# A DLRM tower on one core: the last group's eleventh small table is picked by one-hot products instead of gathered

## The chip, the cores and the metric

The kernel runs on one core of a Trainium2 chip. The metric is the device time of one launch in microseconds (us), lower is better. The five engines of the core have a queue each: TensorE (PE, its weight loads shown as PEld), VectorE (DVE), ScalarE (ACT), GpSimd (POOL) and SyncE (SP). They work side by side and wait for each other on semaphores.

## The reference, cut to what matters

For each of 2048 samples, one row is looked up in each of 26 tables; the rows and the dense features are multiplied pairwise, and the products go through three dense layers. Thirteen of the tables have 1000 rows, the others 1250 to 125000; a row is 128 float32 numbers.

```python
def _L0_rec_ref(dense_features, sparse_values):
    sd = jnp.einsum('bfd,bd->bf', sparse_values, dense_features)
    ss = jnp.einsum('bfd,bgd->bfg', sparse_values, sparse_values)
    iu, ju = jnp.triu_indices(F, k=1)
    pairs = ss[:, iu, ju]
    return jnp.concatenate([dense_features, sd, pairs], axis=1)
e = jnp.stack([tbl_0[ids[:, 0]], ..., tbl_25[ids[:, 25]]], axis=1)
z = _L0_rec_ref(r_dense_features, e)
h = jnp.concatenate([z, r_dense_features], axis=1)
h = jnp.maximum(h @ W_top1 + b_top1, 0.0)
h = jnp.maximum(h @ W_top2 + b_top2, 0.0)
y = h @ W_top3
```

## The kernel before

The batch goes in 8 groups (`NGROUP`) of 256 samples, each of two tiles of 128: group g has the tiles 2g and 2g+1, so that the last group, 7 (`LAST`), has the tiles 14 and 15. Lines are those of the kernel before.

**Two ways to look up a row.** Ten of the tables with 1000 rows (`PICKED`, L58) lie in SBUF all the time, split into a high and a low part (`table_hi`, `table_lo`). DVE turns the ids of 256 samples into one-hot columns (`make_onehot`, L765: eight comparisons), and PE multiplies: `pick(g, k)` (L451) is 16 matmuls, 8 chunks of the vocabulary by two parts, with the sum in half of a PSUM bank E0 or E1. ACT copies two such results at once into `ET` (`copy_picked`, L638). The one-hots go round in a ring of three (`RING`); the ids come as rows, broadcast to all partitions by SP (`load_rows`, L366) into a ring of six (`ROWRING`).

The other sixteen tables (`GATHERED`, L59) are gathered: POOL issues one indirect DMA per tile and table (L441), 32 per group, in order of the tables, into a ring `E` of three tiles. A tile's 17 slots (dense and 16 tables) are transposed on PE in five units (`TRUNS`, L97): four slots each in units 0 to 3, the last table alone in unit 4. `transpose_rows` (L467) waits for the gathers of one unit; ACT and DVE copy the result to `ET` (DVE the units 1 and 3 of a group's second tile, L776).

**What follows.** `gram` (L483) makes all pair products of a group from `ET`, ACT copies them to `shared`, they are written to HBM (`squares`) and read back as `zT` with the pairs on the partitions (`read_pairs`, L317). Layer 1 takes `zT` in a high part (ACT, L685) and a low part (DVE, L803), layers 2 and 3 follow.

**The order of the work** is written out by hand and runs one group ahead: while group g is in its layers, PE picks and transposes for g+1. For g = 6 PE's row from L600 on is: pick(7,0), gram units 4 to 7, pick(7,1), the dense part of layer 1, pick(7,2) to pick(7,5), the transposes of tile 14 (L609), pick(7,6) and pick(7,7), layer 1 with the high and then the low part of `zT`, pick(7,8), layer 2, pick(7,9), then the first two transposes of tile 15 (L593). DVE makes the one-hots 5 to 9 for group 7 in a row (L799), then `zT_lo`, then its share of layer 1's and 2's ends (L831 to L855). The last group has no successor; at its end PE repeats matmuls that nobody reads (`keep_busy`, L515) while its squares go to HBM and back. `bank_of` and the list `USES` (L141) say which use of a PSUM bank follows which; the waits on banks are counted from them.

## Time and profile before

| what | value |
|---|---|
| median of 3 runs | 359.25 us (358.45 to 359.28) |
| the profiled execution, device time | 361.49 us |
| its span in the profile | 359.6 us |
| PE busy in the span | 328.8 us, 91% |
| POOL busy | 253.7 us, 71% |
| DVE busy | 268.9 us, 75% |
| ACT busy | 140.5 us, 39% |

The profile's times come from the one profiled execution. All points of time in it count from the start of the span. The difference between its device time and its span, 1.89 us, lies around the span. The chain of waits is followed back from the last instruction, at each step to what released it; "issue" is time for which the profile shows no releaser.

### The profile page before, as it was taken

To read this page: it belongs to the slowest core of one execution; us is meant where nothing else is said; L and a number is where in the kernel's file an instruction comes from. 1 tells how busy PE (TensorE), PEld (TensorE's weight loads), DVE (VectorE), ACT (ScalarE), POOL (GpSimd) and SP (SyncE) were. 2 spreads that over 40 slices of the span, in tenths; PEclk is the share of its full clock that TensorE was granted. 3 is DMA by queue.
4 is the path that set the end of the run, shared out by engine and by line. 5 is a ranking of instruction groups with operands and counts; after the bars stand their busy time and mean duration, and the time that the engine had idled before them with its cause. 6 is when DMAs were issued, how large, how long until landed. Compare 5 with 4: busy or idle time off the path is not lost.

```text
span 359.6 us, 10493 instructions
## 1 busy us (share of the span) xinstructions
PE 328.8 (91%) x4256; PEld 317.1 (88%) x4256; DVE 268.9 (75%) x763; ACT 140.5 (39%) x238; POOL 253.7 (71%) x266
## 2 busy tenths in 40 slices
PE   0486678999999999999999999999999999899996
PEld 0485568999999999999999999999999989899895
DVE  4789899797689786898679768979679767953113
ACT  1345445242533344153525253243515253524402
POOL 5777777777777777777777777777777777776210
PEclk9999899999999999999999999999999999999999
DMA  6999675675455444544366935473367845422320
GB/s 137 263 260 291 221 115 127 179 124 111 88 149 127 103 111 98 166 103 122 80 172 119 111 104 139 133 120 97 83 168 110 125 86 159 109 53 53 84 48 0
DMA packets 42807, 45.38 MB, mean 126 GB/s; under 512 B 22721, under 2 KB 35735, under 8 KB 42759
## 3 DMA queue, kind: packets, MB, share of 16 engines
q1 hardware_dynamic: 29109, 22.93, 31.3%
q0 software_dynamic: 8384, 16.87, 18.3%
q10 hardware_dynamic: 5266, 4.90, 4.5%
q8 instruction: 34, 0.56, 0.6%
q14 instruction: 14, 0.11, 0.1%
HBM read 38.47 MB, written 6.20 MB: 124 GB/s over the span
## 4 chain that ended last, share of the span: by engine, by line
PE 48%; POOL 24%; issue 10%; DVE 8%; DMA 6%; ACT 2%; SPq 1%; ACTq 0%; DVEq 0%
POOL E L441 24%; PE bank_E L461 23%; PE bank_G L498 9%; DVE onehot L772 5%; PE bank_H L530 4%; DMA shared<-in_tbl 3%; PE bank_T L480 3%; PE bank_G L552 2%; PE bank_H L536 2%; DVE table_lo L871 2%; PE bank_H L512 2%; PE bank_G L560 1%; DMA rows<-in_rows 1%; PE bank_H L480 1%; DMA E<-in_tbl,idx 1%
## 5 line engine op out<-in xcount | busy, mean ns | idle before, releaser
L441 POOL DMA_INDIRECT E<-in_tbl,idx x256 | 249.9, 976 | 80.7 <-issue 76.9
L772 DVE TENSOR_SCALAR onehot<-rows,vid 128x256 fp32r<-128x256 int32 x640 | 199.6, 385 | 23.6 <-PE bank_E L461 19.8
L461 PE MATMUL bank_E<-onehot,table_hi 128*128 128x256 f32 x640 | 161.5, 291 | 24.6 <-DVE table_lo L871 24.0
L461 PE MATMUL bank_E<-onehot,table_lo 128*128 128x256 f32 x640 | 158.6, 286 | 0.0
L461 PEld LDWEIGHTS bank_E<-onehot,table_hi 128*128 128x128 f32 x640 | 125.1, 196 | 26.0 <-DVE table_lo L871 25.6
L461 PEld LDWEIGHTS bank_E<-onehot,table_lo 128*128 128x128 f32 x640 | 125.2, 196 | 0.4 <-issue 0.4
L644 ACT ACTIVATE ET<-bank_E 128x512 f32<-128x512 f32 x40 | 32.9, 822 | 99.2 <-PE bank_E L461 99.2
L498 PEld LDWEIGHTS bank_G<-ET 128*54 128x54 f32 x2048 | 53.6, 130 | 7.9 <-issue 6.0
L498 PE MATMUL bank_G<-ET 128*54 128x54 f32 x2048 | 56.5, 214 | 2.2 <-DVE ET L779 1.9
L661 ACT ACTIVATE shared<-bank_G 119x432 f32<-119x432 f32 x64 | 34.0, 532 | 33.8 <-PE bank_G L498 28.0
L827 DVE TENSOR_SCALAR bank_H<-bank_H,b_sb 128x256 f32<-128x256 f32 x32 | 13.3, 486 | 21.0 <-PE bank_H L536 21.0
L530 PE MATMUL bank_H<-zT_hi,w1p_hi 128*128 128x256 f32 (+1 forms) x96 | 23.0, 281 | 0.4 <-ACT zT_hi L690 0.4
L530 PE MATMUL bank_H<-zT_hi,w1p_lo 128*128 128x256 f32 (+1 forms) x96 | 22.9, 280 | 0.0
L779 DVE COPY ET<-bank_T 128x512 f32<-128x512 f32 x8 | 5.5, 691 | 22.5 <-PE bank_T L480 22.5
L480 PE MATMUL bank_T<-ident,E 128*128 128x128 f32 x128 | 20.1, 280 | 0.9 <-DMA E<-in_tbl,idx 0.9
L635 ACT ACTIVATE ET<-bank_T 128x512 f32<-128x512 f32 (+1 forms) x32 | 19.0, 628 | 2.6 <-PE bank_T L480 2.2
L530 PEld LDWEIGHTS bank_H<-zT_hi,w1p_hi 128*128 128x128 f32 (+1 forms) x96 | 18.1, 188 | 0.5 <-issue 0.5
L530 PEld LDWEIGHTS bank_H<-zT_hi,w1p_lo 128*128 128x128 f32 (+1 forms) x96 | 18.2, 189 | 0.0
L552 PE MATMUL bank_G<-h1T_hi,w_hi 128*128 128x256 f32 x64 | 15.6, 283 | 0.4 <-issue 0.3
L480 PEld LDWEIGHTS bank_T<-ident,E 128*128 128x128 f32 x128 | 14.1, 140 | 2.1 <-DMA E<-in_tbl,idx 1.1
L698 ACT ACTIVATE h1T_hi<-bank_H,b_sb 128x256 fp32r<-128x256 f32 x16 | 6.7, 471 | 22.9 <-PE bank_H L536 22.9
L552 PE MATMUL bank_G<-h1T_hi,w_lo 128*128 128x256 f32 x64 | 15.4, 281 | 0.0
(61 smaller groups left out, 290.0 us busy)
## 6 DMA issues: line engine op xcount, KB each, us to landing
rows<-in_rows SPq DMA_DIRECT2D x80, 128.0 KB, 7.3
shared<-in_tbl SPq DMA_DIRECT2D x10, 512.0 KB, 6.6
E<-in_tbl,idx POOLq DMA_INDIRECT x256
squares<-shared ACTq DMA_DIRECT2D x14, 189.0 KB
squares<-shared SPq DMA_DIRECT2D x14, 189.0 KB
zT<-squares SPq DMA_DIRECT2D x56, 26.0 KB
dense<-in_dense SPq DMA_DIRECT2D x8, 128.0 KB
E<-in_w1p ACTq DMA_DIRECT2D x1, 768.0 KB, 8.2
```

Source lines behind the costliest of these rows:

```text
L441: pool.indirect_dma_start(out=E[:, tile % ETILES, table, :], out_offset=None, in_=gathered_tables[table], in_offset=bass.IndirectOffsetOnA ...
L461: last = nc.tensor.matmul(bank[bank_of(("PICK", g, unit))][:, half * GROUP:(half + 1) * GROUP], part[:, k, c * D:(c + 1) * D], onehot[:, n ...
L480: last = nc.tensor.transpose(bank[b][:, k * P:(k + 1) * P], src, ident[:, :])
L498: last = nc.tensor.matmul(bank[b][r0:r0 + PROWS, k * PROWS:(k + 1) * PROWS], pair, pair, start=True, stop=True, tile_position=(0, r0))
L512: nc.tensor.matmul(l1_out(m), w[:, m * P:(m + 1) * P], x[:, :], start=(m % 2 == 0 and n == 0), stop=False)
L530: nc.tensor.matmul(l1_out(m), w[0:n, c, m * P:(m + 1) * P], zT_hi[0:n, c, :], start=False, stop=False)
L552: nc.tensor.matmul(bank[bank_of(("L2", g, u))][:, 0:GROUP], w[:, c, u * P:(u + 1) * P], h1T_hi[:, c, :], start=(c == 0 and w is w2_hi), st ...
L635: nc.scalar.activation(et_slots(u), t_rows(g, u), ACT.Copy).then_inc(bank_empty[bank_of(("T", g, u))], 1)
L644: nc.scalar.activation(ET[:, :, :, s:s + n], bank[b][:, 0:n * GROUP].rearrange("d (f j p) -> d p j f", f=n, j=NJ), ACT.Copy).then_inc(bank ...
L661: nc.scalar.activation(out, bank[b][0:ROWS, 0:UNIT_P * PROWS].rearrange("m (k c) -> m c k", k=UNIT_P), ACT.Copy).then_inc(bank_empty[b], 1)
L772: last = nc.vector.tensor_scalar(onehot[:, n % RING, c, :], rows_sb[n % ROWRING][:, :], vid[:, c:c + 1], None, op0=ALU.is_equal)
L827: last = nc.vector.tensor_scalar(l1_out(m), l1_out(m), b1_sb[:, m:m + 1], 0.0, op0=ALU.add, op1=ALU.max)
```

## The change

The table 23, the eleventh of those with 1000 rows, goes to the last place of `GATHERED` (it was the fourteenth of the sixteen; the tables 24 and 25 move up by one). For the groups 0 to 6 it is still gathered. For group 7 POOL leaves its gather out in both tiles, PE leaves out unit 4 of both tiles' transposes, and the row comes from an eleventh pick, pick(7,10).

Its 512 KB come by one DMA of SP into the `E` buffer of tile 13, behind group 6's pair reads and ahead of the last row loads. ACT makes its high part behind pick(7,7)'s copy, over `table_hi` of the first picked table, whose last pick is then done; DVE makes the low part and the eleventh one-hot behind its second h1 low part of group 6; PE picks behind pick(7,9), into bank E0; ACT copies the result, half a bank, into slot 16 of `ET`.

```diff
+EXTRA = [f for f in range(NF) if VOCAB[f] == SMALL][NX]
+GATHERED = [f for f in range(NF) if f not in PICKED and f != EXTRA] + [EXTRA]
...
+def turned(g, t):
+    return range(NT * t, NT * (t + 1) - (g == LAST))
...
+    extra_raw = E[:, (TILES * LAST - 1) % ETILES, 0:VC, :].rearrange("p a b -> p (a b)")
...
                     read_pairs(sync, g, sync_reads(g))
+                    if g + 1 == LAST:
+                        wait_full(sync, "T", g, 2 * NT - 1)
+                        sync.dma_start(extra_raw, gathered_extra.rearrange("(p c) d -> p (c d)", c=VC)
+                                       ).then_inc(extra_loaded, 16)
...
-                    for run, (s, n) in enumerate(TRUNS):
+                    for run, (s, n) in enumerate(TRUNS[:len(turned(g, t))]):
...
+                if k == NX:
+                    pe.wait_ge(extra_lo_ready, 1)
...
-                            part[:, k, c * D:(c + 1) * D], onehot[:, n % RING, c, :],
+                            part[:, k % NX, c * D:(c + 1) * D], onehot[:, n % RING, c, :],
...
-                        wait_copied(pe, "PICK", g, range(NPU))
+                        wait_copied(pe, "PICK", g, range(NPU + (g == LAST)))
...
-                    transpose_rows(g + 1, range(NT))
+                    transpose_rows(g + 1, turned(g + 1, 0))
...
                     pick(g + 1, 9)
+                    if g + 1 == LAST:
+                        pick(LAST, NX)
...
                     copy_picked(g + 1, 3)
+                    if g + 1 == LAST:
+                        act.wait_ge(extra_loaded, 16)
+                        act.wait_ge(onehot_used, picked(LAST, 0))
+                        nc.scalar.activation(table_hi[:, 0, :], extra_raw, ACT.Copy).then_inc(extra_hi_ready, 1)
...
                     copy_picked(g + 1, 4)
+                    if g + 1 == LAST:
+                        copy_picked(LAST, NPU)
...
                     make_onehot(g + 2, 0)
+                elif more:
+                    dve.wait_ge(extra_hi_ready, 1)
+                    nc.vector.tensor_tensor(table_lo[:, 0, :], extra_raw, table_hi[:, 0, :].bitcast(F32),
+                                            op=ALU.subtract).then_inc(extra_lo_ready, 1)
+                    make_onehot(LAST, NX)
```

Where the instructions stand, at three places. First PE at the transposes of tile 14 (bank_T and bank_G, from `E`); the rows that follow are pick(7,6). Before, L480 is the transpose and L461 the pick:

```order
L480 MATMUL bank_T<-ident,dense 128x128
L480 MATMUL bank_T<-ident,E 128x128 x7
L480 MATMUL bank_G<-ident,E 128x128 x8
L480 MATMUL bank_T<-ident,E 128x128
L461 MATMUL bank_E<-onehot,table_hi 128x256
```

After, where these lines are L504 and L485:

```order
L504 MATMUL bank_T<-ident,dense 128x128
L504 MATMUL bank_T<-ident,E 128x128 x7
L504 MATMUL bank_G<-ident,E 128x128 x8
L485 MATMUL bank_E<-onehot,table_hi 128x256
```

The single transpose of unit 4 is gone, and pick(7,6) follows unit 3 at once.

Second DVE from `zT_lo` of group 6 to the first copy of group 7's transposes. Before:

```order
L803 TENSOR_TENSOR zT_lo<-zT,zT_hi 128x768
L827 TENSOR_SCALAR bank_H<-bank_H,b_sb 128x256 x4
L820 TENSOR_TENSOR h1T_lo<-bank_H,h1T_hi 128x512 x2
L845 TENSOR_SCALAR shared<-shared,w_sb 128x256
L849 TENSOR_SCALAR shared<-bank_G,b_sb 128x256
L854 SCALAR_TENSOR_TENSOR shared<-shared,w_sb 128x256
L779 COPY ET<-bank_H 128x128x4
```

After:

```order
L836 TENSOR_TENSOR zT_lo<-zT,zT_hi 128x768
L860 TENSOR_SCALAR bank_H<-bank_H,b_sb 128x256 x4
L853 TENSOR_TENSOR h1T_lo<-bank_H,h1T_hi 128x512 x2
L877 TENSOR_TENSOR table_lo<-E,table_hi 128x1024
L805 TENSOR_SCALAR onehot<-rows,vid 128x256 x8
L883 TENSOR_SCALAR shared<-shared,w_sb 128x256
L887 TENSOR_SCALAR shared<-bank_G,b_sb 128x256
L892 SCALAR_TENSOR_TENSOR shared<-shared,w_sb 128x256
L812 COPY ET<-bank_H 128x128x4
```

One subtraction over 1024 columns and eight comparisons stand ahead of the three instructions that end layer 2.

Third SP's queue behind the pair reads of group 6 (the last of them is the row with 13x4x64). Before:

```order
L328 DMA zT<-squares 26x4x64 x2
L328 DMA zT<-squares 13x4x64
L371 DMA rows<-in_rows 128x256
L287 DMA last_squares<-shared 28x864 x4
```

After:

```order
L343 DMA zT<-squares 26x4x64 x2
L343 DMA zT<-squares 13x4x64
L435 DMA E<-in_tbl 128x1024
L386 DMA rows<-in_rows 128x256 x2
L302 DMA last_squares<-shared 28x864 x4
```

The table's load stands ahead of the row load of pick(7,9), and the row load of pick(7,10) is new.

## Rows read from the trace of the kernel before

**Rows 1.** The page: busy time by engine, then PE by fortieths of the span.

```profile
PE 328.8 (91%) x4256; PEld 317.1 (88%) x4256; DVE 268.9 (75%) x763; ACT 140.5 (39%) x238; POOL 253.7 (71%) x266
...
PE   0486678999999999999999999999999999899996
```

**Rows 2.** Waits of POOL, whole span: us in total, times, longest.

```profile
POOL E L441 <- issue: 76.9, 252, 0.3
```

**Rows 3.** The chain of waits, 308 to 322 us: start, us, what.

```profile
308.80 0.94 POOL E L441
...
310.05 3.23 DMA E<-in_tbl,idx
...
313.64 3.84 PE bank_E L461 x32
317.49 2.82 PE bank_H L530 x24
```

**Rows 4.** Timeline of PE, tiles 12 and 14: start, us, what, [idle before].

```profile
272.77 0.27 PE L480 MATMUL bank_T<-ident,E 128*128 128x128 f32 x1
272.83 0.36 PE L461 MATMUL bank_E<-onehot,table_hi 128*128 128x256 f32 x1
...
311.75 0.66 PE L480 MATMUL bank_G<-ident,E 128*128 128x128 f32 x4
313.32 0.33 PE L480 MATMUL bank_T<-ident,E 128*128 128x128 f32 x1 [0.91 <-DMA E<-in_tbl,idx]
313.42 0.36 PE L461 MATMUL bank_E<-onehot,table_hi 128*128 128x256 f32 x1
```

**Rows 5.** Timeline of DVE, prologue and groups 5 and 6.

```profile
47.21 1.27 DVE L871 TENSOR_TENSOR table_lo<-shared,table_hi 128x1024 fp32r<-128x1024 f32 x1
...
282.89 1.29 DVE L820 TENSOR_TENSOR h1T_lo<-bank_H,h1T_hi 128x512 fp32r<-128x512 f32 x2
284.10 2.60 DVE L772 TENSOR_SCALAR onehot<-rows,vid 128x256 fp32r<-128x256 int32 x8
...
304.82 10.05 DVE L772 TENSOR_SCALAR onehot<-rows,vid 128x256 fp32r<-128x256 int32 x32 [0.97 <-PE bank_E L461]
...
318.07 0.94 DVE L803 TENSOR_TENSOR zT_lo<-zT,zT_hi 128x768 fp32r<-128x768 f32 x1
...
323.47 1.29 DVE L820 TENSOR_TENSOR h1T_lo<-bank_H,h1T_hi 128x512 fp32r<-128x512 f32 x2
```

**Rows 6.** Timeline of PE, from pick(7,9)'s end to gram's second half.

```profile
328.23 0.27 PE L480 MATMUL bank_H<-ident,dense 128*128 128x128 f32 x1
...
334.28 0.27 PE L480 MATMUL bank_H<-ident,E 128*128 128x128 f32 x1
335.43 3.44 PE L498 MATMUL bank_G<-ET 128*54 128x54 f32 x128 [0.88 <-DVE ET L779]
```

**Rows 7.** Timeline of SP's queue: the row load of pick(7,9).

```profile
311.15 0.36 SPq L371 DMA_DIRECT2D rows<-in_rows  x1
```

**Rows 8.** The chain of waits, prologue: a table's load, issue to landing.

```profile
27.86 10.41 DMA shared<-in_tbl
```

**Rows 9.** Line 371 alone, issued at 28.23, behind that table: time to landing.

```profile
DMA to landing us min/median/max: 10.4/10.4/10.4
```

**Rows 10.** DMA issues of 512 KB each: KB, median us to landing.

```profile
shared<-in_tbl SPq DMA_DIRECT2D x10, 512.0 KB, 6.6
...
shared<-in_w SPq DMA_DIRECT2D x1, 512.0 KB, 3.7
```

**Rows 11.** Line 378 alone, the ten table loads of the prologue.

```profile
DMA to landing us min/median/max: 5.3/6.6/10.4
```

**Rows 12.** Timeline of ACT: a table's high part; the first work behind pick(7,7)'s copy.

```profile
40.46 1.06 ACT L737 ACTIVATE table_hi<-shared 128x1024 fp32r<-128x1024 f32 x1 [1.10 <-DMA shared<-in_tbl]
...
321.06 0.84 ACT L698 ACTIVATE h1T_hi<-bank_H,b_sb 128x256 fp32r<-128x256 f32 x2 [2.70 <-PE bank_H L536]
```

**Rows 13.** Timeline of POOL: the last gather of tile 15.

```profile
330.15 0.95 POOL L441 DMA_INDIRECT E<-in_tbl,idx  x1 [0.30 <-issue]
```

More of the change, by code:

```diff
@@ L58 @@
 PICKED = [f for f in range(NF) if VOCAB[f] == SMALL][:NX]
-GATHERED = [f for f in range(NF) if f not in PICKED]
+EXTRA = [f for f in range(NF) if VOCAB[f] == SMALL][NX]
+GATHERED = [f for f in range(NF) if f not in PICKED and f != EXTRA] + [EXTRA]
 NG = len(GATHERED)
@@ L127, in group_uses @@
     more = g + 1 < NGROUP
+    full = NT if more else NT - 1
     out = uses("T", [NT, NT + 1])
@@ L130, in group_uses @@
     out += uses("G", [0, 1]) + uses("T", [NT + 2]) + uses("G", [2, 3])
-    out += uses("T", [NT + 3, NT + 4])
+    out += uses("T", range(NT + 3, NT + full))
     out += uses("PICK", [0], g + 1) if more else []
@@ L134, in group_uses @@
     if more:
-        out += uses("PICK", [1, 2], g + 1) + uses("T", range(NT), g + 1) + uses("PICK", [3], g + 1)
+        out += uses("PICK", [1, 2], g + 1) + uses("T", turned(g + 1, 0), g + 1) + uses("PICK", [3], g + 1)
     out += uses("L2", [0, 1])
-    out += uses("PICK", [4], g + 1) if more else []
+    out += uses("PICK", [4] if g + 1 < LAST else [4, NPU], g + 1) if more else []
     return out if more else out + uses("L3", [0])
@@ L642, in copy_picked @@
                 act.wait_ge(onehot_used, picked(g, ks[-1]))
-                s, n = NG + 1 + ks[0], len(ks)
+                s, n = (NG + 1 + ks[0] if unit < NPU else NG), len(ks)
                 nc.scalar.activation(ET[:, :, :, s:s + n],
@@ L943 @@
         host[f"tbl_{f}"] = np.ascontiguousarray(inputs[f"tbl_{f}"])
-    for f in PICKED:
+    for f in PICKED + [EXTRA]:
         padded = np.zeros((VP * VC, D), np.float32)
```

22 lines of the change are left out of this document (15 added, 7 removed).

## The prediction

> **What bounds the kernel now.** I read the page first, then the waits of POOL, then the chain of waits from its end backwards, and then the timelines of PE and DVE around the places that the chain names. PE is busy in 91% of the span, and nine tenths or more in nearly every slice from the seventh to the 38th [rows 1]. So two engines are near their limit. PE is the one. The other is POOL: its row shows 71% busy, but its only lasting idle time is 0.3 us behind each of its gathers, 252 times with nobody to wait for [rows 2]. It is a clock that gives one gather every 1.25 us (308.80, 310.05: [rows 3]) from start to end, whatever the others do: 32 gathers x 1.25 = 40.1 us per group. PE's period is 39.3 us: the lone transpose of tile 12 stands at 272.77, and the same one of tile 14 would without its wait stand one period later, at about 312.1 [rows 4]. So POOL falls behind PE by about 0.8 us per group, and the chain shows where it shows at last: the gather issued at 310.05, tile 14's last, lands 3.23 us later, and PE has waited 0.91 us for it [rows 3, 4]. Beyond that point the chain is PE's again up to the grams, then the round trip through HBM. Everything that the change touches lies between 305 and 335 us.
>
> **Part 1: one gather less in tile 14.** Unit 4 is gone; pick(7,6) now follows unit 3. Unit 3's four transposes start at 311.75, and a group of four takes 0.66 where one takes 0.33, a step of 0.11 us; so they are through at 312.19, and the pick starts 0.06 later, as it does behind the lone transpose of tile 12 (272.77 to 272.83) [rows 4]: 312.25 instead of 313.42, which is -1.17 us. Unit 3's last gather keeps its place in POOL's row (the one at 308.80), so it comes no sooner than before. The gain cannot be above one gather's step and one transpose, 1.25 + 0.11 = 1.36, and it is the transpose alone, 0.11, if PE does not really wait there. I take 1.17. Is pick(7,6) itself ready? The 32 comparisons from 304.82 on are the one-hots 5 to 8; the seventh is done three quarters of 10.05 us later, at 312.36, and pick(7,7) wants it at 314.2 only, so yes [rows 5].
>
> **Part 2: one gather less in each tile of the rest.** Tile 15's last gather goes out at 330.15 [rows 13]; with tile 14's landing time of 3.23 it is there at 333.4, and PE comes to it at 334.28 [rows 6]. It is not waited for, and 2.5 us sooner buys nothing. Unit 4's transpose there stands beside DVE's copy of unit 3, for which PE waits 0.88 us [rows 6]: it is hidden too, 0.
>
> **Part 3: the eleventh pick.** 16 matmuls, half of the 32 of pick(7,6) and pick(7,7) that take 3.84 us: 1.92 [rows 3]. PE has nothing idle between 313.4 and 334.4 that it could fill, so the whole of it is on the path: +1.92. Its copy on ACT is half as long as the others and runs beside the eight transposes and the layer 3 matmul that stand between the pick and the first gram: 0. The gram's new wait is met then.
>
> **Part 4: DVE has to make it ready.** The low part of the table and the one-hot stand behind h1T_lo, which starts at 323.47 and hands over after 1.21 (282.89 to 284.10 in group 5). The low part is 1.27 less an overlap of 0.08, as that between these two rows, so 1.19; a one-hot is 2.51 (a quarter of 10.05) to 2.60 [rows 5]. 323.47 + 1.21 + 1.19 + 2.51 to 2.60 = 328.38 to 328.47. Without a wait PE would start the pick where it now starts the dense transpose, at 328.23 [rows 6]. Both move together with part 1. Wait of PE: 0.15 to 0.24, and some hundredths for the signal: I take +0.22, from 0 (a quick one-hot) to 0.5. Behind it on DVE are queued the three small instructions that end layer 2. Each is as wide as a comparison, which takes 0.31, so they are about 1 us in all, or 1.5 at most with PSUM as a source; layer 3 asks for the last one after the pick and eight transposes, 1.92 + 8 x 0.11 = 2.8 us behind the one-hot, so they stay covered. POOL's gathers go on meanwhile, as they did in group 5.
>
> **Part 5: SP's queue.** The 512 KB table is issued at 311.15, where the row load of pick(7,9) stood [rows 7], and that row load 0.37 later, behind it. In the prologue a table issued at 27.86 landed 10.41 us later, at 38.27, and the row load issued behind it at 28.23 landed after 10.4, at 38.6, 0.4 behind the large one [rows 8, 9]. Here the one-hot of pick(7,9) can start once DVE has done the one before, at 304.82 + 10.05 = 314.87 [rows 5]. If the table takes 3.7 us, as the same size did when less else ran [rows 10], the row is there at 311.15 + 3.7 + 0.4 = 315.25, the one-hot ends at 317.7, and zT_lo, behind it on DVE with 0.94, at 318.6 [rows 5]. PE asks for zT_lo at the end of the high part of layer 1, 317.49 + 2.82 - 1.17 = 319.14 [rows 3]: nothing lost, 0.5 to spare. With the prologue's shortest table, 5.3 us [rows 11], it all comes 1.6 later, at 320.2, and PE stands for 1.05 us. The transfers around 311 us are fewer than in the prologue, so I stay near the lower end: +0.2, from 0 to 1.05. The new row load, of pick(7,10), has until 325 us. ACT's high part, 1.06 us, falls into the 2.70 us in which it waited for layer 1, provided the table is there by about 318.8 [rows 12]; 311.15 + 6.6, the median of all ten, is 317.75, so this is 0.
>
> The Trainium skill speaks on this place ("DMA: Bandwidth & Descriptors", section on queues, rings and completion order): a DMA of SP is spread over one ring on each of the 16 DMA engines, and on each "descriptors are consumed in ring order". By that rule the row load cannot pass the table, and the trace agrees (38.27 and 38.6). If it could pass, part 5 would be 0 and the sum 0.2 lower.
>
> **The sum.** -1.17 + 0 + 1.92 + 0.22 + 0.20 = +1.17 us. Against the profiled execution: 361.49 + 1.17 = 362.66. That execution took 2.24 us more than the median of the runs; I find no reason that this would fall on the stretch changed, and put the same sum on the median: 359.25 + 1.17 = 360.4 us, 0.33% more. A measurement of this kernel can tell about 0.3%, 1.08 us, from no change, so the forecast stands almost on that line, and the terms that I am unsure of are mostly such as can grow.
>
> **The rivals.**
> *The rows come late.* The table's load goes as in the prologue, 5.3 us or more, zT_lo becomes what layer 1 waits for: 1.05 in place of 0.2 gives +2.0, 361.3; at 6.6 us it is 362.6. For it: the same queue has just taken eleven pair reads of small pieces. Against it: traffic at that time is lower than in the prologue, and the row load came in time before.
> *The gather was no bound.* PE's 0.91 us of waiting is the small difference of two long rows; where POOL is a little quicker than in the profile, or its landing, part 1 gives 0.11 only. Then -0.11 + 1.92 + 0.22 = +2.03, with zT_lo no longer pressed: 361.3. Against it: POOL's step is the same to a hundredth from start to end.
> *The pick fills a hole (the other side).* PE would wait for tile 15's last gather too, were it to land more than 0.9 us later than tile 14's did. Then in the kernel before PE stands at unit 4 of tile 15, and the eleventh pick is paid out of that wait, since 2.5 us fewer gathers come before unit 3. Each tenth above 0.9 takes a tenth off the sum: at 2.1 us over it the sum is no change, and from 3.1 us over it is -1.1, 358.1. The trace has 0.9 of slack there and no wait at all, so this is unlikely.
>
> **How the numbers follow.** Forecast 0.62, with sums from +0.6 to +1.7; 0.35 of it lies above the line of 1.08 and 0.27 below. Late rows 0.15, all above the line. No bound at the gather 0.10, above. The hole 0.13, of which 0.08 is no change and 0.05 is faster. So slower 0.60, no change 0.35, faster 0.05. The range that holds 8 in 10 goes from 359.3 (+0.05: half of the hole's cases left out) to 361.8 (+2.55: rows late with a table of about 5.8 us; beyond it are the slowest tables).
>
> **What would show it.** 254 gathers in place of 256. No wait of 0.91 at tile 14, and pick(7,6) about 1.2 us sooner than 313.42. 648 pick matmuls of each part in place of 640. A short idle of PE, 0.1 to 0.5, before the last pick, released by DVE's one-hot. zT_lo ending between 318.5 and 319.5; an idle of PE before the low part of layer 1 released by it is the late row. The dense transpose of tile 15 at about 329.4 instead of 328.23, and all that follows later by the same amount. I am wrong if that point moves by less than 0.8 or more than 1.7 us, or if something behind it moves on its own.

## The result, and the profile after

| | kernel before | changed kernel |
|---|---|---|
| median, us (4 executions each, beside each other) | 359.14 (358.45 to 359.28) | 363.78 (362.37 to 365.77) |
| ratio | | 1.0101 [1.0052, 1.0151] |
| the profiled execution: device time, span | 361.49, 359.6 | 365.17, 363.3 |

The changed kernel is slower, by more than forecast: 4.64 us by the medians. The ratio with its 95% interval is an estimate of its own and not the quotient of the medians; by it the difference is 3.6 us, from 1.9 to 5.4. The four executions fall into two pairs, 362.4 twice and 365.2 and 365.8. Later timings of the same two kernels (below) give 362.1 and 362.2 against 360.35, so that the four hold more of the long kind than is usual: above 364 us are two of these four, and two of the 25 later ones.

The page shows that the change does what it says: 254 gathers in place of 256, and 4270 matmuls in place of 4256 [rows 1], the 16 of the eleventh pick less two transposes.

```profile
PE 331.4 (91%) x4270; PEld 319.5 (88%) x4270; DVE 272.3 (75%) x772; ACT 141.8 (39%) x238; POOL 250.5 (69%) x264
...
L463 POOL DMA_INDIRECT E<-in_tbl,idx x254 | 246.6, 971 | 79.7 <-issue 76.3
```

The timeline of PE (start, us, what, [idle before]) in group 0 and at tile 14 answers to [rows 4]:

```profile
80.88 0.39 PE L554 MATMUL bank_H<-zT_hi,w1p_hi 128*128 128x256 f32 x1 [0.91 <-ACT zT_hi L711]
...
311.07 0.27 PE L504 MATMUL bank_T<-ident,dense 128*128 128x128 f32 x1
311.18 0.93 PE L504 MATMUL bank_T<-ident,E 128*128 128x128 f32 x7
311.94 1.04 PE L504 MATMUL bank_G<-ident,E 128*128 128x128 f32 x8
312.74 0.36 PE L485 MATMUL bank_E<-onehot,table_hi 128*128 128x256 f32 x1
```

Tile 14 has no wait left. The chain of waits (start, us, what) from there to tile 15 answers to [rows 3]:

```profile
311.37 0.68 DVE onehot L805 x2
312.05 6.23 DMA rows<-in_rows
...
318.30 2.63 DVE onehot L805 x8
320.93 0.94 DVE zT_lo L836
...
321.90 1.70 PE bank_H L560 x12
323.60 1.92 PE bank_E L485 x16
...
328.35 3.84 PE bank_E L485 x32
332.19 0.87 PE bank_H L504 x8
```

A new link stands in it, the 6.23 us of a row load. It is the load of pick(7,9), issued behind the table in SP's queue, as this timeline shows:

```profile
306.73 4.88 SPq L343 DMA_DIRECT2D zT<-squares  x11
311.64 0.36 SPq L435 DMA_DIRECT2D E<-in_tbl  x1
312.05 2.05 SPq L386 DMA_DIRECT2D rows<-in_rows  x2
```

The table itself is not slow. The DMA issues of this profile give it 4.1 us from issue to landing, so it is there at 315.7, and the row load, issued 0.41 us behind it, lands at 318.27, 2.5 us after the table:

```profile
E<-in_tbl SPq DMA_DIRECT2D x1, 512.0 KB, 4.1
```

DVE waits for it, and PE for DVE; the last pick's one-hot is in time (timelines of DVE, and of PE):

```profile
318.30 2.63 DVE L805 TENSOR_SCALAR onehot<-rows,vid 128x256 fp32r<-128x256 int32 x8 [2.62 <-DMA rows<-in_rows]
...
327.68 2.18 DVE L805 TENSOR_SCALAR onehot<-rows,vid 128x256 fp32r<-128x256 int32 x8
```

```profile
321.90 1.70 PE L560 MATMUL bank_H<-zT_lo,w1p_hi 128*128 128x256 f32 x12 [2.28 <-DVE zT_lo L836]
```

I count from the dense transpose of tile 14 to that of tile 15, "the stretch" from here on. Its ends are the first transposes of tile 14 and 15 in PE's timeline, and all that the change touches lies in it.

| piece | before | after | difference |
|---|---|---|---|
| start to dense transpose of tile 14 | 310.31 | 311.07 | +0.76 |
| to pick(7,6) | 3.11 | 1.67 | -1.44 |
| to the low part of layer 1 | 6.89 | 9.16 | +2.27 |
| the low part | 1.43 | 1.70 | +0.27 |
| to the end of pick(7,9) or pick(7,10), the stretch's end | 6.49 | 8.42 | +1.93 |
| from there to the end of the span | 31.37 | 31.28 | -0.09 |

The sum is +3.7 us. I don't count the first row to the change: PE waits 0.91 us in group 0 for `zT_hi`, behind writes of the squares that took 8.20 us, and the point of tile 14 lies anywhere from 308.25 to 311.07 in the 20 profiles of this study, whatever the kernel. The stretch, 17.92 before and 20.95 after, is what I put down to the change: +3.03 where I had forecast +1.17. `zT_lo` ended at 321.85, not between 318.5 and 319.5, and the dense transpose of tile 15 moved by 3.79 us, outside the 0.8 to 1.7 that I had given as the sign of being right.

### The profile page after: what moved, and what is told of

It is laid out like the page before. It is cut to its first block, busy times and chain, and to the rows that moved or that the text cites. A ratio compares the mean times of both kernels' runs of the same rounds, so it can differ in the third digit from the quotient of the medians.

```text
span 363.3 us, 10531 instructions
## 1 busy us (share of the span) xinstructions
PE 331.4 (91%) x4270; PEld 319.5 (88%) x4270; DVE 272.3 (75%) x772; ACT 141.8 (39%) x238; POOL 250.5 (69%) x264
## 4 chain that ended last, share of the span: by engine, by line
PE 73%; DVE 13%; DMA 7%; ACT 2%; SPq 2%; issue 1%; ACTq 1%; DVEq 0%
PE bank_E L485 34%; PE bank_G L522 14%; DVE onehot L805 10%; PE bank_H L554 6%; PE bank_G L576 4%; PE bank_T L504 4%; PE bank_H L560 3%; PE bank_H L536 2%; DVE table_lo L909 2%; DMA squares<-shared 2%; PE bank_G L584 2%; PE bank_H L504 2%; DMA rows<-in_rows 2%; DMA ident<-in_ident 1%; PE bank_G L504 1%
## 5 line engine op out<-in xcount | busy, mean ns | idle before, releaser
L463 POOL DMA_INDIRECT E<-in_tbl,idx x254 | 246.6, 971 | 79.7 <-issue 76.3
L805 DVE TENSOR_SCALAR onehot<-rows,vid 128x256 fp32r<-128x256 int32 x648 | 202.2, 385 | 27.6 <-PE bank_E L485 19.1
L485 PE MATMUL bank_E<-onehot,table_hi 128*128 128x256 f32 x648 | 163.6, 291 | 24.1 <-DVE table_lo L909 23.8
L485 PE MATMUL bank_E<-onehot,table_lo 128*128 128x256 f32 x648 | 160.8, 287 | 0.0
L485 PEld LDWEIGHTS bank_E<-onehot,table_hi 128*128 128x128 f32 x648 | 126.7, 196 | 25.7 <-DVE table_lo L909 25.3
L485 PEld LDWEIGHTS bank_E<-onehot,table_lo 128*128 128x128 f32 x648 | 126.9, 196 | 0.2 <-issue 0.2
L670 ACT ACTIVATE ET<-bank_E 128x512 f32<-128x512 f32 (+1 forms) x41 | 33.5, 817 | 100.1 <-PE bank_E L485 97.1
L504 PE MATMUL bank_T<-ident,E 128*128 128x128 f32 x127 | 19.8, 280 | 0.0
L317 POOL DMA_DIRECT2D zT<-last_squares x6 | 3.6, 614 | 17.8 <-DMA last_squares<-shared 17.8
```

Source lines behind the costliest of these rows:

```text
L463: pool.indirect_dma_start(out=E[:, tile % ETILES, table, :], out_offset=None, in_=gathered_tables[table], in_offset=bass.IndirectOffsetOnA ...
L485: last = nc.tensor.matmul(bank[bank_of(("PICK", g, unit))][:, half * GROUP:(half + 1) * GROUP], part[:, k % NX, c * D:(c + 1) * D], onehot ...
L504: last = nc.tensor.transpose(bank[b][:, k * P:(k + 1) * P], src, ident[:, :])
L670: nc.scalar.activation(ET[:, :, :, s:s + n], bank[b][:, 0:n * GROUP].rearrange("d (f j p) -> d p j f", f=n, j=NJ), ACT.Copy).then_inc(bank ...
L805: last = nc.vector.tensor_scalar(onehot[:, n % RING, c, :], rows_sb[n % ROWRING][:, :], vid[:, c:c + 1], None, op0=ALU.is_equal)
```

## The experiments

Each kernel was timed 12 times (a1 13, e11 6 times) beside the kernel before on the same chip, in five batches on three chips: e1 to e4 (median of the kernel before 359.96), b0 and e6 to e8 (360.34), a1, e5, e9 and e10 (360.35), a2 and e11 to e13 (360.35), e14 and e15 (360.28). The first two rows of the table are the four executions of the result. "PE waits" is what its timeline marks as idle within the stretch. "No wait" in the column before it means that DVE did not wait for the row; where the profile gives the landing all the same, it is added.

| run | median us | ratio | stretch us | row load of pick(7,9): issue to landing us | PE waits us |
|---|---|---|---|---|---|
| before | 359.14 | | 17.92 | | gather 0.91 |
| after | 363.78 | 1.0101 | 20.95 | 6.2 | `zT_lo` 2.28 |
| a1_after_again | 362.14 | 1.0038 [1.0017, 1.0059] | 23.10 | 6.8 | `zT_lo` 2.93 |
| a2_after_third | 362.21 | 1.0040 [1.0013, 1.0066] | 18.90 | 4.1 | none marked |
| e4_no_extra | 359.92 | 0.9997 [0.9980, 1.0015] | 16.70 | 4.3 | none marked |
| e3_load_only | 361.35 | 1.0033 [1.0011, 1.0055] | 18.20 | 5.0 | `zT_lo` 1.17 |
| e1_rows_first | 361.41 | 1.0049 [1.0029, 1.0069] | 18.66 | 4.1 | none marked |
| e12_rows_first_2 | 361.65 | 1.0028 [0.9999, 1.0056] | 19.99 | 5.8 | `zT_lo` 1.25 |
| e7_rows_ahead_reads | 361.29 | 1.0030 [1.0013, 1.0046] | 18.66 | no wait | none marked |
| e13_rows_ahead_2 | 361.35 | 1.0020 [0.9991, 1.0048] | 18.74 | no wait | none marked |
| e2_table_early | 363.38 | 1.0089 [1.0066, 1.0113] | 20.17 | 4.8 | `zT_lo` 1.25 |
| e6_act_queue | 362.09 | 1.0057 [1.0030, 1.0085] | 19.57 | 5.2 | `zT_lo` 0.65 |
| e8_half_table | 361.89 | 1.0032 [1.0001, 1.0062] | 20.38 | 5.4 | `zT_lo` 1.46 |
| e11_double_load | 365.58 | 1.0132 [1.0085, 1.0179] | 21.13 | 6.1 | `zT_lo` 2.22 |
| e5_pick_first | 359.93 | 0.9985 [0.9964, 1.0005] | 17.30 | 3.2 | `zT_lo` 0.44 |
| e15_pick_first_2 | 359.91 | 0.9992 [0.9974, 1.0009] | 18.51 | no wait | gather 1.70 |
| e9_unit3_early | 361.07 | 1.0014 [0.9993, 1.0034] | 17.82 | no wait, 3.0 | gather 0.99 |
| e10_both | 360.41 | 0.9998 [0.9979, 1.0017] | 16.73 | no wait, 3.6 | none |
| e14_pick_and_rows | 360.73 | 1.0012 [0.9988, 1.0036] | 16.58 | no wait | behind it |

The timeline leaves PE's shortest waits unmarked. They show in the starts of the matmuls, which are 0.12 us apart while PE runs without a wait. In a2 there are two such places (timeline of PE), ahead of the low part of layer 1 and ahead of the last pick:

```profile
318.96 0.28 PE L554 MATMUL bank_H<-zT_hi,w1p_lo 95*128 95x256 f32 x1
319.23 1.70 PE L560 MATMUL bank_H<-zT_lo,w1p_hi 128*128 128x256 f32 x12
...
327.31 0.28 PE L485 MATMUL bank_E<-onehot,table_lo 128*128 128x256 f32 x1
327.58 0.39 PE L485 MATMUL bank_E<-onehot,table_hi 128*128 128x256 f32 x1
327.80 0.28 PE L485 MATMUL bank_E<-onehot,table_lo 128*128 128x256 f32 x1
```

At the second place the steps are 0.27 and 0.22 in place of 0.12 twice, 0.25 us lost; the one-hot ended 0.06 us before 327.58. At the first it is 0.15, and 0.10 more because the twelve matmuls then have 1.53 to the next start where they have 1.43 without a wait, again 0.25. With these the rows of the stretch add up. e4 lost 0.20 at the low part; without that the removal alone has 16.50. Unit 4's transpose adds 0.11 and the eleventh pick 1.92. The wait for the last pick's one-hot adds 0.25 in eight of the eleven profiles that have the pick, nothing in the first profile and in a1, and less than 0.1 in e12. Waits for the gather or for `zT_lo` come on top; the latter cost 0.25 to 0.3 more than the mark says (2.55 for the 2.28 of the first profile). So e1, e7 and e13 are 16.50 + 1.92 + 0.25 = 18.67 (18.66, 18.66 and 18.74 measured), a2 is 18.67 + 0.25 = 18.92 (18.90), the first profile 16.50 + 1.92 + 2.55 = 20.97 (20.95), and the kernel before is 16.61 with 1.31 at tile 14, 0.91 of it marked. What remains is to tell which of it shows in timed runs, and why.

### Both kernels again

The kernel before once more, to see whether the wait at tile 14 is always there, and the changed kernel twice, unchanged.

> The kernel before, unchanged, for a second profile of it. If the wait of 0.91 us for tile 14's last gather is there in most executions, it is seen again (0.5 us or more). If it depends on the prologue, where gathers of 1.2 to 2 us length and the DMA traffic differ between executions, it may be absent, and PE goes straight through the lone transpose as in e3, whose gathers are those of before.

> The changed kernel, unchanged, timed beside the other kernels and the kernel before on one chip, with more runs than the four of the result. If the two costs found so far (1.9 us of picking, about 2 us of waiting for the late row load) are typical: 0.9% to 1.1% above before, and in its profile a wait of PE of 1.5 to 2.5 us before the low part of layer 1. If the row load is as late only in some executions: 0.7% or less, with a wide spread.

> The changed kernel, unchanged, beside the three others of this batch. Queue theory: 0.4% to 1.0% above before, and above both kernels with the rows in front by 0.5 to 2 us. If the late row load is rare: within 0.3 us of them in the median, with a few executions 3 us above.

The kernel before took 360.64 us, with PE waiting 1.20 us at tile 14 for the last gather. The changed kernel came out 0.38% and 0.40% slower by the ratios, about 1.4 us, and 1.8 and 1.9 us slower by the medians. But its two profiled executions differ by 4.2 us in the stretch. In a1 the row load landed latest of all, and there PE also lost clock. The chain of a1, and its windows (stretch, its length, busy share and instructions of PE, PEld, DVE, ACT and POOL, the granted clock, DMA share, GB/s):

```profile
310.70 6.78 DMA rows<-in_rows
...
321.02 2.54 PE bank_H L560 x12
323.56 2.58 PE bank_E L485 x16
```

```profile
320.00:321.00 1.00, 0.00 (x0) 0.00 (x0) 0.96 (x2) 0.00 (x0) 0.71 (x1) 1.00 0.23 61
321.00:322.00 1.00, 0.98 (x6) 0.98 (x7) 0.00 (x0) 0.00 (x0) 0.78 (x1) 0.76 0.02 4
322.00:323.00 1.00, 1.00 (x7) 1.00 (x6) 0.00 (x0) 0.68 (x2) 0.92 (x1) 0.50 0.22 66
...
324.00:325.00 1.00, 1.00 (x6) 1.00 (x6) 1.00 (x4) 0.48 (x1) 0.70 (x2) 0.54 0.10 25
325.00:326.00 1.00, 1.00 (x11) 1.00 (x10) 0.96 (x3) 0.12 (x1) 0.69 (x2) 1.00 0.14 41
```

PE stood still for 2.93 us; then the granted clock went from 1.00 to 0.50, from 2.4 to 1.2 GHz, until about 324.9. The low part took 2.54 in place of 1.70, pick(7,8) 2.58 in place of 1.92, together 1.50 us more. In the first profile of the changed kernel, where PE had stood for 2.28 us, the clock stayed at 1.00. In a2 the row came 4.1 us after its issue, and PE lost 0.25 us before the low part (timeline of DVE; PE's is above):

```profile
315.70 2.55 DVE L805 TENSOR_SCALAR onehot<-rows,vid 128x256 fp32r<-128x256 int32 x8 [0.66 <-DMA rows<-in_rows]
...
325.00 2.52 DVE L805 TENSOR_SCALAR onehot<-rows,vid 128x256 fp32r<-128x256 int32 x8
```

So the same kernel has a row load of 4.1, 6.2 or 6.8 us in this place, and by it 0.25, 2.55 or about 3.2 us of waiting and, once, 1.5 us of clock. The table ahead of it landed 4.0, 4.1 and 4.2 us after its issue in the three: it is the distance from the table to the row that varies, 0.5, 2.5 and 3.0 us. The first profiled execution and a1's, with the long waits, took 365.2 and 365.8 us.

### The removal alone, and the load alone

e4 takes the extra pick, its table and its row load out; slot 16 of group 7 is then not written, and nothing is computed in its place. Against the changed kernel:

```diff
-                        pick(LAST, NX)
...
-                        sync.dma_start(extra_raw, ...).then_inc(extra_loaded, 16)
-                    elif n == NX * NGROUP:
-                        load_rows(LAST, NX)
```

> The changed kernel without the eleventh pick and all that makes it (table load, row load, high and low part, one-hot, copy): the last table's two gathers and transposes for group 7 are left out, so slot 16 of group 7 keeps stale data. It times the removal alone. If the gather of tile 14 was a bound as the trace of before shows (0.91 us wait): 0.9 to 1.3 us faster than before. If PE does not wait there in most executions: 0 to 0.3 us faster.

e3 is the kernel before with the 512 KB load in the changed kernel's place, of data that nobody reads. Against before:

```diff
+                    if g + 1 == LAST:
+                        wait_full(sync, "T", g, 2 * NT - 1)
+                        sync.dma_start(extra_raw, picked_tables[0].rearrange("(p c) d -> p (c d)", c=VC)
+                                       ).then_inc(extra_loaded, 16)
```

> The kernel before with one thing added: a 512 KB table load at the place in SP's queue where the change puts it, into the same buffer, whose content nobody reads. No gather less, no pick more. Queue theory: the row load lands about 6 us after the table's issue, zT_lo at 321.3 instead of 319.0, PE asks for it at 320.3, so 0.8 to 2.3 us slower than before. Rival (the load is harmless; what costs is DVE's and ACT's added work): no change.

The removal alone brings pick(7,6) 1.44 us nearer and shortens the stretch by 1.22 us, yet no gain is measured: 0.9997 [0.9980, 1.0015], from 0.7 us faster to 0.5 slower. The load alone costs 0.33% (0.11% to 0.55%), about 1.2 us, 1.4 by the medians, within the 0.8 to 2.3 expected. Here the table landed after 3.7 us and the row 1.7 us behind it. PE's timeline shows the wait:

```profile
320.13 1.70 PE L544 MATMUL bank_H<-zT_lo,w1p_hi 128*128 128x256 f32 x12 [1.17 <-DVE zT_lo L811]
```

Where does e4's gain go? In its profiled execution the span is 1.2 us shorter than before, while its tile 15 starts 1.96 earlier; 0.76 are lost behind it, where the chain no longer runs on PE but on SP's queue:

```profile
336.36 0.30 SPq L317
...
343.60 0.36 SPq L317
...
344.00 2.11 DMA zT<-last_squares
```

SP issues the reads of the first half of the squares from 336.36 on and, without a break, those of the second half, the last at 343.60. In the kernel before that last transfer starts at 345.51 in the chain; shifted by PE's 1.96 it would be 343.55, so SP adds 0.45, and the transfer 0.28. That is one loss. It is read from one profile: in the second profile of the kernel before, from tile 15 to the end takes 31.60 and not 31.37, and in e4 32.13. It also leaves some 0.5 us of the gain, which the interval of the timing allows. Another account of the missing gain is not excluded: the wait at tile 14 is there in both profiles of the kernel before and in e9, but not in e3, so some of the timed executions may have had none. e14 below shows a second loss.

### The queue: order, size and place of the table's load

e1 and e12 are the same kernel, in two batches: both row loads stand ahead of the table. Against the changed kernel:

```diff
                     read_pairs(sync, g, sync_reads(g))
-                    if g + 1 == LAST:
-                        ... the table's load ...
                 load_next_rows(range(NX * (g + 2) - 1, NX * (g + 3) - 1))
+                if g + 1 == LAST:
+                    ... the table's load ...
```

> The changed kernel with one thing moved: in SP's queue the last two row loads (picks 9 and 10 of group 7) stand ahead of the 512 KB table load instead of behind it. Queue theory (the row load is late because it stands behind the table in the same queue): the one-hot of pick(7,9) no longer waits 2.6 us for its rows, PE's idle of 2.3 us before the low part of layer 1 goes, and the time comes 2 to 2.5 us below the changed kernel, about 1 us above the kernel before. Bandwidth theory (any 512 KB in flight at that time slows the rows, in whatever order): the wait stays at 1.5 us or more and the time within 1 us of the changed kernel.

> The changed kernel with the last two row loads ahead of the table load in SP's queue, again. The pick's 1.92 us less what the missing gather gives: 0.3% to 0.5% above before, no execution near 365.

e7 and e13, again one kernel, have the row loads ahead of the eleven pair reads too:

```diff
                     write_squares(sync, g, (0, 1))
+                    if g + 1 == LAST:
+                        load_next_rows(range(NX * (g + 2) - 1, NX * (g + 3) - 1))
                     read_pairs(sync, g, sync_reads(g))
```

> The changed kernel with the last two row loads moved ahead of group 6's pair reads in SP's queue (their ring places are free by then) and the table load left behind the reads. If what is late are the rows alone: no wait of DVE for rows, no wait of PE before the low part, time as e1 or up to 0.3 us below it, 0.4% to 0.5% above before; the spread of the runs is that of before. If the pair reads, 0.4 to 0.8 us later now, become the late thing, zT_hi is what PE waits for and the time is 0.5 to 1 us above e1.

> The changed kernel with the last two row loads ahead of group 6's pair reads, again: 0.3% to 0.5% above before, the smallest spread of the four, no wait of DVE for rows in its profile.

Both profiles of the latter show no wait for a row: DVE makes five one-hots, 40 comparisons, without a gap (timeline of DVE in e13):

```profile
303.40 12.32 DVE L807 TENSOR_SCALAR onehot<-rows,vid 128x256 fp32r<-128x256 int32 x40 [0.71 <-PE bank_E L487]
```

Their stretches, 18.66 and 18.74, are the removal's 16.50, one pick and the 0.25 us for its one-hot. Their medians are 0.9 and 1.0 us above the kernel before, with intervals of 0.13% to 0.46% and -0.1% to 0.5%. So the pick is what is left once no row is late. Beside a2, in the same batch, e13 is 0.86 us lower (361.35 and 362.21), more than the spread of the twelve executions each explains; e12's 0.56 lies within it. With the rows ahead of the table but behind the pair reads, the row load took 4.1 us in e1 and still 5.8 in e12, where PE waited 1.25: the table in front is not all of it.

e2 has the table issued at 297.23, 14 us sooner, ahead of the writes of the squares:

```diff
                     load_dense(g + 2)
+                if g + 1 == LAST:
+                    ... the table's load ...
                 if g < LAST:
```

> The changed kernel with the table load issued about 11 us earlier, ahead of the writes of group 6's squares in SP's queue. Queue theory: as with the rows first, no wait of PE before the low part of layer 1, about 1 us above the kernel before, provided the squares written behind the table (189 KB each) are not late themselves; if they are, zT_hi comes up to 2 us later and PE waits for that instead. Bandwidth theory: the wait before the low part goes as well, since the load is over by then, so this run alone does not tell the two apart.

Its ratio is 1.0089, above the 1.0038 and 1.0040 of the changed kernel in its later timings, in the wrong direction for "only the order counts". The row load, with no table anywhere near it, took 4.8 us behind the pair reads, and `zT_hi` waited 0.97 us for those reads themselves. Why its median is 363.4 while the profiled stretch is 20.17 is open.

e6 issues the table on ACT's queue, so that nothing large stands in SP's queue:

```diff
                     copy_picked(g + 1, 2)
+                    if g + 1 == LAST:
+                        wait_full(act, "T", g, 2 * NT - 1)
+                        act.dma_start(extra_raw, ...).then_inc(extra_loaded, 16)
```

> The changed kernel with the table load issued by ACT instead of SP, behind ACT's own five pair reads of group 6, at nearly the same moment (about 311 us); the row loads stand on SP's queue right behind its pair reads, with no table ahead. Queue theory: rows land as with the rows first, 4 to 4.5 us after their issue, and the time is that of e1, 0.5% above before. Bandwidth theory: the 512 KB share the 16 DMA engines with the rows whichever queue they are on, the rows land 5.5 us or more after their issue, PE waits 1 us or more before the low part of layer 1, and the time lies near the changed kernel's, 0.9% to 1.0% above before.

SP then issues the two row loads in 0.84 us where it needed 2.05, but the first lands no sooner than 5.2 us, which lies between the two theories (timelines of SP and of DVE):

```profile
311.05 0.84 SPq L386 DMA_DIRECT2D rows<-in_rows  x2
```

```profile
316.31 2.54 DVE L804 TENSOR_SCALAR onehot<-rows,vid 128x256 fp32r<-128x256 int32 x8 [1.20 <-DMA rows<-in_rows]
```

e8 loads half of the table (the other half is stale), e11 loads a second 512 KB behind the first, which nobody reads:

```diff
-                        sync.dma_start(extra_raw, gathered_extra.rearrange("(p c) d -> p (c d)", c=VC)
+                        sync.dma_start(extra_raw[:, 0:VC // 2 * D],
+                                       gathered_extra.rearrange("(p c) d -> p (c d)", c=VC)[:, 0:VC // 2 * D]
                                        ).then_inc(extra_loaded, 16)
```

```diff
                                        ).then_inc(extra_loaded, 16)
+                        sync.dma_start(E[:, (TILES * LAST - 1) % ETILES, VC:2 * VC, :]...,
+                                       picked_tables[0]...).then_inc(second_loaded, 16)
```

> The changed kernel with only half of the table's columns loaded (256 KB; four of the eight chunks of the eleventh pick's table are stale). Queue theory, a table costs the rows its own transfer time: of the 1.8 to 2.2 us that the load added to the rows' landing, half goes; PE's wait before the low part of layer 1 falls from 2.3 to 1.2 us and the time to 0.7% to 0.8% above before. Rival (what costs is one more DMA in the queue, not its bytes): the wait stays at 2 us and the time at 1.0%.

> The changed kernel with a second table load of 512 KB (into the free half of the same buffer, read by nobody) between the first and the row loads. Queue theory: the rows land 1.8 to 2.2 us later again, 8 us or more after the first table's issue; DVE waits 4.5 us or more, PE 4 us or more before the low part of layer 1; 1.8 to 2.5 us above the changed kernel in this batch. If the queue's order is not what makes the rows late: within 0.5 us of the changed kernel.

```profile
315.28 2.35 DVE L806 TENSOR_SCALAR onehot<-rows,vid 128x256 fp32r<-128x256 int32 x8 [2.18 <-DMA rows<-in_rows]
```

```profile
317.65 2.43 DVE L810 TENSOR_SCALAR onehot<-rows,vid 128x256 fp32r<-128x256 int32 x8 [2.81 <-DMA rows<-in_rows]
```

(The first is e8's timeline of DVE, the second e11's.) Doubling the load in the queue costs 3.4 us by the medians, 365.58 against 362.21 in the same batch, more than the 1.8 to 2.5 expected; all six executions lie at 364.7 or above, where four of the 29 of the changed kernel do. But e11's profile is not what the queue theory asked for: the row landed 7.0 us after the first table's issue, not 8 or more, and PE waited 2.22 us, not 4, no more than in the first profile of the changed kernel. So the place is sensitive to what stands there, and where all of the 3.4 us go isn't shown. Halving the load changes little: the table's half landed after 3.1 us, the row 5.4 us after its own issue, and the median is 361.89. The Trainium skill ("DMA: Bandwidth & Descriptors", section "Queues, rings and completion order") has it that on each DMA engine descriptors are consumed in ring order; the pair e13 and a2 agrees with that, and in no profile did the row land before a table issued ahead of it in the same queue. It also says that a copy is split across at most 16 such rings, not always 16, a limit that the prediction left out. It is not the whole cause here, since e6 has the table in another queue and e2 has it 14 us earlier, and the row still takes 5.2 and 4.8 us.

One thing is in all of the kernels with the pick and in none of the others: the second row load, that of pick(7,10), right behind the first. With no table ahead, one row load alone took 3.0, 3.2, 3.6 and 4.3 us (e9, e5, e10, e4), and the first of two 4.1, 4.8, 5.2 and 5.8 (e1, e2, e6, e12). With a table ahead it was 5.0 alone (e3), and 4.1, 6.2 and 6.8 as the first of two (the changed kernel). That the second row load holds up the first is a rival to the queue's order that these rows suggest and no run tried: none differs from another by the second row load alone.

### Can the wait at tile 14 be had for less?

If the 0.91 us at tile 14 were PE's to win, a mere change of order would do it. e5, and e15, which is the same kernel, put pick(7,6) ahead of unit 4. Against before:

```diff
-                    transpose_rows(g + 1, range(NT))
-                    for k in (6, 7):
-                        pick(g + 1, k)
+                    transpose_rows(g + 1, range(NT - 1))
+                    pick(g + 1, 6)
+                    transpose_rows(g + 1, [NT - 1])
+                    pick(g + 1, 7)
```

> The kernel before with one thing moved: in every group pick(g+1,6) stands ahead of the lone transpose of the last gathered table, so that PE has 1.9 us of work while the last gather lands. Nothing is removed. If PE's wait at tile 14 (0.9 to 1.2 us in two of three profiles with sixteen gathers) is there in most timed executions: 0.8 to 1.2 us faster than before, 0.2% to 0.3%. If not, or if something else holds the end then, as the removal alone (e4, no difference) suggests: within 0.15% of before. In its profile no wait of PE for tile 14's gather.

> The kernel before with pick(g+1,6) ahead of the lone transpose, as e5, again. Last time 0.9985 of before (0.9964 to 1.0005). If the gain is real: 0.1% to 0.2% faster again; if it was chance: no difference.

The ratios are 0.9985 and 0.9992, with 1 in both intervals. In e5's profile PE meets no gather. In e15's it waits for the one before the last (timeline of PE, and the chain):

```profile
309.12 0.60 PE L480 MATMUL bank_G<-ident,E 128*128 128x128 f32 x4
311.42 0.66 PE L480 MATMUL bank_G<-ident,E 128*128 128x128 f32 x4 [1.70 <-DMA E<-in_tbl,idx]
```

```profile
306.83 4.55 DMA E<-in_tbl,idx
```

PE and POOL were both 2 us ahead of the first profile's there (308.25 for 310.31 and 306.83 for 308.80). What cost unit 3 its 1.70 us is a landing of 4.55 us, where tile 14's last gather had 3.23: the single landing can decide, too. e9 parts gram's units 2 and 3 in the last group, so that unit 3 of tile 15 is transposed sooner; e10 is e5 and e9 together. e14 is e5 with the row load of pick(g+1,9) ahead of the pair reads in every group.

```diff
+                    gram(g, [2])
+                    transpose_rows(g, [NT + 3])
+                    gram(g, [3])
+                    transpose_rows(g, [NT + 4])
```

```diff
                     write_squares(sync, g, (0, 1))
+                    load_next_rows([NX * (g + 2) - 1])
                     read_pairs(sync, g, sync_reads(g))
```

> The kernel before with one thing moved in the last group: the transposes of unit 3 of tile 15 stand ahead of gram unit 3 instead of behind it, so that DVE copies them while PE multiplies. PE's wait of 0.9 us for that copy (seen in all profiles) goes. If nothing else is late there: 0.8 us faster, 0.2%. If the gathers of tile 15 are then waited for (unit 3's last one lands at about 332, PE now comes at 333.1), or the first half's write to HBM sets the end, as the chain of e4 shows: 0 to 0.3 us.

> The two moves together, in the kernel before. If both waits are real and independent: 1.6 to 2.0 us faster than before, 0.5%. If the removal of the wait at tile 14 is worth nothing in timed executions: 0.2%, as the second alone. If PE, once early, runs into tile 15's last gather (POOL does not move): the second half of the gain is lost and it is 0.2% to 0.3%.

> The kernel before with pick(g+1,6) ahead of the lone transpose of the last gathered table, and the row load of pick(g+1,9) ahead of the pair reads in SP's queue, in every group. Nothing is removed. If the wait at tile 14 is there in most executions and was given back by late rows: 0.8 to 1.3 us faster than before, 0.2% to 0.35%, and 0.3 us or more faster than e15; no wait of DVE for rows in its profile. If the wait is rare in timed executions: within 0.15% of before, and as e15.

None gains. e9 trades DVE's copy for ACT's, which PE awaits nearly as long, 0.69 for 0.88 (its timeline of PE):

```profile
335.17 3.45 PE L498 MATMUL bank_G<-ET 128*54 128x54 f32 x128 [0.69 <-ACT ET L640]
```

e14 is the clearest: the shortest stretch of all, 16.58, and the longest remainder, 34.03. Its chain, its timeline of PE, and one window:

```profile
329.63 3.71 DMA E<-in_tbl,idx
```

```profile
333.38 0.33 PE L481 MATMUL bank_H<-ident,E 128*128 128x128 f32 x1 [1.30 <-DMA E<-in_tbl,idx]
334.23 5.00 PE L499 MATMUL bank_G<-ET 128*54 128x54 f32 x128 [0.51 <-ACT ET L637]
```

```profile
335.00:336.00 1.00, 1.00 (x28) 1.00 (x26) 0.25 (x1) 0.01 (x1) 0.26 (x1) 0.50 0.00 0
```

PE, 2.4 us earlier at tile 15 than in the first profile, while POOL's last gather is only 0.5 earlier (329.63 for 330.15), is now at unit 4 before it lands, waits 1.30 and 0.51 us, and then runs at half clock, so that gram's second half takes 5.00 in place of 3.44 [rows 6]. The gathers' landings are about a microsecond from PE's row, from tile 14 (0.91 late) to the end of tile 15 (0.9 in hand, by the prediction's working). How many of the timed executions lose this is not known; e14's twelve spread over 3.6 us, e15's over 2.0.

## Why the prediction was wrong

The forecast was slower by 1.17 us, and the recorded measurement is slower by 4.64, above the range. The step that failed is part 5's "0.4 behind the large one": the table landed in 4.0 to 4.2 us where I had 3.7, but the row came 0.5, 2.5 and 3.0 us behind it in the three profiles, and `zT_lo` with it. The later timings, +1.8 and +1.9 us by the medians (+1.4 by the ratios), lie 0.2 to 0.7 us above the forecast and, put on 359.25, inside the range; but that is in part luck, since a gain of 1.17 that doesn't show and a late row stand in place of what I added up.

- **Part 1, -1.17.** About right in the trace: pick(7,6) came 1.44 nearer in the first profile and in e4's, above the bound of 1.36, since unit 3 had waited a little too. As a term of the sum it is not borne out: e4 is worth 0 (-0.2% to +0.15%), e5 and e15 are 0.4 us faster by their medians, with 1 in both intervals. The silent step, that what PE wins at tile 14 reaches the end, failed in part. I had worked out that POOL has 0.9 us of slack at tile 15 and no more, and the chain has SP read the squares in a row; I asked neither which of the two would be met when PE came 1.2 us sooner. Nor is POOL the even clock that I called it: single gathers took up to 2 us.
- **Part 2, 0.** Right: from tile 15 to the end it is 31.28 and 31.37.
- **Part 3, +1.92.** Right: the chain has 3.84 for 32 matmuls where it had 1.92, and the stretches add up with it. In time e7 and e13, where no row is late, are about 1.0 us above the kernel before, against a removal worth 0: some of the price of the pick and its one-hot, 2.17, may be paid by the same slack that swallows part 1. This last is argued from the sums, no run shows it alone.
- **Part 4, +0.22.** Right by the mechanism and the size in eight of eleven profiles, a2 among them: 0.25 us. PE would have come for the one-hot 4.76 us after the start of `h1T_lo`, as forecast; it was done after 4.85 in a2 (2.52 for the one-hot), where I had 4.91 to 5.00. In the first profile and in a1 it was done after 4.52, since it took 2.18 and 2.19, and there was no wait.
- **Part 5, +0.20, from 0 to 1.05.** This is the term that failed by size, and the place was the right one. I took a row load at 315.25, from a table of 3.7 us plus 0.4; measured were 318.27, 317.48 and 315.68 in the three profiles of the changed kernel. The marked waits of PE were 2.28 and 2.93, and in a2 a short one; the term was 2.55, 4.7 with the lost clock, and 0.25. The 0.4 came from one pair of loads in the prologue; that the eleven pair reads ahead or the second row load behind make the difference is likely, and not shown. e3 gives the term by itself in time: +1.2 us by its ratio. In the same batch as a2, the kernels with the rows first (e12) and ahead of the reads (e13) are 0.56 and 0.86 lower.
- **The lost clock** was in no rival. Of the three profiles of the changed kernel one has it. That the long executions of the recorded measurement, 365.2 and 365.8, are of these two kinds, a late row without it and with it, is shown for the first by its profile, and for the second only likely.
- **The rivals.** "The rows come late" is what happened, with a term of 2.55 to 4.7 us against the 1.05 that I had given it at 5.3 us, though the table took 4.1: not the table's time was the matter. A chance of 0.15 was too small: it decides in two of three profiles. "The gather was no bound" has the right value for its term, about 0, but its reason is not shown: the wait was there in both profiles of the kernel before, 0.91 and 1.20 us, and absent in e3. "The pick fills a hole" is false, as no unit of tile 15 waits for a gather in any profile of the two kernels.

**What stays open.** The row load takes 3.0 to 6.8 us in this place, from one execution to the next. Its order in the queue explains part of it (e7 and e13 never wait, e11 costs 3.4 us more), but neither the table in front (e2, e6) nor its size (e8) sets it alone; the second row load, also new, is the nearest rival and was never taken away by itself. Nor is it known why e2 is the slowest of the single moves.

## What to carry to other kernels

The price of a transfer that is put in front of another in a busy queue is not its own time, and not the same pair's distance in the prologue: here the large load was on time in every profile, and the small one came 0.5 to 3.0 us behind it. Ask for the latest landing, and put the small load that an engine waits for ahead of everything large or split. Before a removed wait is counted as a gain, look at the other rows that run beside the busy engine with a microsecond of slack: here SP's reads took 0.7 us of it in one profile and the next gather all of it in another. And where a late transfer makes TensorE wait, count the clock that it can cost, since here 0.65 us more of waiting made the stretch 2.15 us longer. Last, take more than one profile before you price a wait: the same kernel had 0.25, 2.55 and 4.7 us in this place.

## What the runs showed of the hardware

- Waits of PE can cost a second time. After 2.93 us idle the granted clock was 0.50 for some 3.5 us (+1.50 us); after 2.28 us it was still 1.00. In e14 two waits of 1.30 and 0.51 us with one transpose between them brought it to 0.50 as well (+1.56 us). So the length of the single wait does not tell whether the clock falls.
- DVE's comparisons took least where POOL issued no gathers any more: the eight of the last one-hot in 2.18 and 2.19 us (the changed kernel and a1, where they began after POOL's last gather), against 2.52 and 2.53 (a2 and e1) with gathers beside them. Other one-hots beside gathers took 2.33 to 2.63, so the size of the effect is uncertain, and that the gathers are its cause was not tried.
- SP needed 0.83 us to issue the two row loads in e1 and 1.99 in e12, which is the same kernel; 0.84 in e6, 1.91 in e2, and 1.62 to 2.06 with a table just ahead (five profiles). What sets it was not tried.
- The gathers are not an even clock: most took 0.95 us, single ones up to 2 us, most of them in the prologue. At tile 14 POOL's row lay 1.7 us apart in the first profiles of the two kernels (308.80 and 307.11 for unit 3's last gather). PE's wait for tile 14's last gather went from none (e3) to 1.20 us (b0), in kernels that have the same gathers.
